# Cross-attention and routed experts on one core: queries placed by transfers, expert choice a turn later, row sends split, and the weighted sum moved behind the key/value projection

**Trace summary.** One profiled execution on the slowest core, in us unless ns is written; L12 is line 12 of the kernel. 1 busy time (PEld: TensorE's weight loads), 2 busy tenths in 40 slices (PEclk: granted clock), 3 DMA queues, 4 the chain that ended last, 5 costly groups with the idle time before them and its releaser, 6 DMA issues.

```text
span 537.6 us, 14646 instructions
## 1 busy us (share of the span) xinstructions
PE 435.5 (81%) x4120; PEld 390.2 (73%) x4120; DVE 413.3 (77%) x1359; ACT 320.1 (60%) x934; POOL 303.4 (56%) x531
## 2 busy tenths in 40 slices
PE   1879899899999999999999861499999999999100
PEld 1668778787877887788878651399999999998000
DVE  7448998999999999999998965176777776766384
ACT  5367778777876787777777620265656666565000
POOL 6634377777777777777776646134445443544200
PEclk9879999999999999999999985599999999999655
DMA  7231442222222222223231114524344343431599
GB/s 225 65 113 43 132 142 75 81 79 80 78 75 82 75 84 74 85 65 89 68 95 53 51 41 129 148 73 131 116 124 130 116 128 119 122 116 60 182 404 351
DMA packets 49559, 60.51 MB, mean 113 GB/s; under 512 B 7615, under 2 KB 43082, under 8 KB 49482
## 3 DMA queue, kind: packets, MB, share of 16 engines
q1 hardware_dynamic: 38026, 38.00, 24.3%
q0 software_dynamic: 6528, 16.86, 9.1%
q10 hardware_dynamic: 4928, 4.72, 2.5%
HBM read 32.86 MB, written 23.27 MB: 104 GB/s over the span
## 4 chain that ended last, share of the span: by engine, by line
PE 68%; DVE 13%; DMA 5%; issue 5%; POOL 3%; SPq 3%; ACT 2%; POOLq 0%; DVEq 0%; ACTq 0%
PE bank L1117 13%; PE bank L1118 11%; PE bank L1119 11%; PE bank L1335 4%; DMA we_l<-expert_out 4%; PE bank L1125 3%; PE bank L1177 3%; PE bank L1231 2%; PE bank L1227 2%; PE bank L1229 2%; PE bank L1228 2%; PE bank L1150 2%; DVE late L835 2%; PE bank L1364 2%; PE bank L1365 2%
## 5 line engine op out<-in xcount | busy, mean ns | idle before, releaser
L527 POOL DMA_INDIRECT expert_out<-probs,late x72 | 70.0, 972 | 93.1 <-ACT probs L720 92.0
L457 POOL DMA_INDIRECT sorted_rows<-row,place_i x64 | 65.9, 1030 | 36.2 <-POOL row L451 25.3
L564 ACT CAST qp_h<-bank 32x256 f16<-32x256 f32 x128 | 46.4, 363 | 31.4 <-PE bank L1150 29.0
L841 DVE TENSOR_TENSOR qp_l<-bank,qp_h 32x256 f16<-32x256 f32 x128 | 52.9, 413 | 4.9 <-ACT qp_h L564 1.9
L1117 PE MATMUL bank<-we_h,xt_h 128*128 x144 | 53.6, 372 | 0.1
L1075 DVE SCALAR_TENSOR_TENSOR probs<-xn,late,bank 128x128 f32<-128x128 f32 x72 | 25.0, 348 | 35.6 <-ACT xn L708 35.6
L708 ACT ACTIVATE xn<-bank 128x176 f32<-128x176 f32 x72 | 22.8, 317 | 42.0 <-PE bank L1119 42.0
L1118 PE MATMUL bank<-we_l,xt_h 128*128 x144 | 47.2, 328 | 0.0
L1119 PE MATMUL bank<-we_h,xt_l 128*128 x144 | 47.1, 327 | 0.0
L1067 DVE TENSOR_TENSOR xt_l<-bank,xt_h 128x256 fp32r<-128x256 f32 x72 | 30.6, 425 | 20.3 <-ACT xt_h L702 16.1
L1335 PE MATMUL bank<-ident,late 128*128 128x128 f32 x144 | 30.7, 296 | 17.4 <-DMA late<-sorted_rows 15.7
(11 more groups left out here) (199 smaller groups left out, 1602.5 us busy)
## 6 DMA issues: line engine op xcount, KB each, us to landing
late<-sorted_rows SPq DMA_DIRECT2D x72, 129.0 KB, 2.1
we_f<-w_exp SPq DMA_DIRECT2D x32, 152.0 KB, 2.4
v_bd<-v_sb SPq DMA_DIRECT2D x128, 34.0 KB, 1.9
ctx_in<-ctx_t SPq DMA_DIRECT2D x32, 128.0 KB, 2.3
we_h<-expert_out SPq DMA_DIRECT2D x8, 512.0 KB, 6.8
we_l<-expert_out SPq DMA_DIRECT2D x8, 512.0 KB, 15.5
x<-x SPq DMA_DIRECT2D x3, 1024.0 KB, 5.8
out<-we_h ACTq DMA_DIRECT2D x8, 256.0 KB, 13.0
```

Source lines behind the costliest of these rows:

```text
L457: pool.indirect_dma_start(sorted_rows, bass.IndirectOffsetOnAxis(ap=place_i[:, t.slot // 2, k, t.par:t.par + 1], axis=0), row[:, k, t.slot ...
L527: pool.indirect_dma_start(expert_out, bass.IndirectOffsetOnAxis(ap=hs[:, r, D:D + 1].bitcast(U32), axis=0), y_sb[:, r % YRING, :], None, b ...
L564: act.copy(q_part(qp_h, t, g), q_bank(g)).then_inc(S["q_h_ready"], 1)
L841: dve.tensor_tensor(q_part(qp_l, t, g), q_bank(g), q_part(qp_h, t, g), ALU.subtract).then_inc(S["q_l_ready"], 1)
```

**Timings so far.**

- Time, median of 3 runs: 540.49 us (539.53 to 540.74)
- Profiled execution, its own time: 539.4 us
- Its span in the trace: 537.6 us
- Busy: PE / DVE / ACT / POOL: 81% / 77% / 60% / 56%
- PE busy, 200 to 320 us (attention, full pipeline): 107.64 of 120.00 us
- DVE busy, 200 to 320 us: 105.99 of 120.00 us
- Granted TensorE clock, 200 to 320 us: 0.99 of full speed

**Task.**

```python
# x, ctx: 64 x 64 x 256.  h = layernorm(x)
q = rms_norm(linear(h, q_w, q_b), norm_q_w)            # 16 heads of 16
k = rms_norm(linear(ctx, k_img_w, k_img_b), norm_k_img_w)
v = linear(ctx, v_img_w, v_img_b)
x = x + linear(softmax(q k^T / 4) v, o_w, o_b)          # the text part of the context is empty here
h = layernorm(x)
probs = softmax(h @ gate_w.T); topw, sel = top_k(probs, 2); topw /= sum(topw)
for each expert e: y_e = (silu(g_e) * u_e) @ w2_e.T     # g_e, u_e = split(h @ w1_e.T), 8 experts, inner width 176
out = x + sum over the two chosen experts of topw * y_e
```

**Change tried.** Four parts. (1) The two parts of the queries are no longer written to their blocks by four small copies on ACT (L564) and four small subtractions on DVE (L841) a tile; one copy and one subtraction over 128 partitions write a small buffer, and four transfers on SP's queue place it. The new layout keeps two heads of one batch element apart, so `score_max` has 16 matmuls with 64 stationary columns instead of 8 with 128. (2) `choose` moves from the end of even turns to the middle of odd turns, and the row counts and `route` follow one turn later. (3) The two row sends of a tile are issued in two turns, with semaphores of their own. (4) On PE, `tr_q` and `weigh` (probabilities times values) move behind `project_kv`; on DVE, `q_lo` moves ahead of `normalise` and the statistics of the coming tile behind it. The pipeline has one turn more at its end.

```diff
-LAST = NT + 6
+LAST = NT + 7
-    qp_h = sb("qp_h", [P, 2, NB, KC, NQ, L], F16)
-    qp_l = sb("qp_l", [P, 2, NB, KC, NQ, L], F16)
+    qp = sb("qp", [P, 2, NQ, 2, KC, NB, L], F16)
+    q_hl = sb("q_hl", [P, 2, D], F16)
...
+        def spread_q(t):
+            need_alone(sp, sp_passed, S["q_l_ready"], t.n + 1)
+            need_alone(sp, sp_passed, S["scored"], t.n - 1)
...
+            for g in range(NQ):
+                part = slice(g * 2 * HD, (g + 1) * 2 * HD)
+                sp.dma_start(qp[part, t.par, g, :, :, :, :].rearrange("p n c b l -> p (n c b l)"),
+                             q_hl[part, :, :].rearrange("p n x -> p (n x)")).then_inc(q_spread[t.par], 16)
...
         def turn(j, s):                                  # SP
+            if Tile(j, s - 1).live:
+                spread_q(Tile(j, s - 1))
...
-            if Tile(j, s).live:
-                spread_v(Tile(j, s))
+            if Tile(j, s - 1).live:
+                spread_v(Tile(j, s - 1))
...
         def turn(j, s):                                  # POOL
             if Tile(j, s + 1).live:
                 ctx_lo(Tile(j, s + 1))
+            if Tile(j, s - 7).live:
+                send(Tile(j, s - 7), 1)
...
             if Tile(j, s - 6).live:
-                send(Tile(j, s - 6))
+                set_ids(Tile(j, s - 6))
+                send(Tile(j, s - 6), 0)
...
         def q_hi(t):                                     # ACT
-            for g in range(NQ):
-                act.copy(q_part(qp_h, t, g), q_bank(g)).then_inc(S["q_h_ready"], 1)
+            act.copy(q_hl[:, 0, :], kq_bank[:, 0:D]).then_inc(S["q_h_ready"], 1)
...
         def q_lo(t):                                     # DVE
-            for g in range(NQ):
-                dve.tensor_tensor(q_part(qp_l, t, g), q_bank(g), q_part(qp_h, t, g), ALU.subtract
-                                  ).then_inc(S["q_l_ready"], 1)
+            dve.tensor_tensor(q_hl[:, 1, :], kq_bank[:, 0:D], q_hl[:, 0, :], ALU.subtract
+                              ).then_inc(S["q_l_ready"], 1)
...
         def turn(j, s):                                  # DVE
             if tile(2).live:
                 find_max(tile(2))
-            if ahead:
-                n = j * SKEW + s + 2 if isinstance(j, int) else None
-                ln1_stats(ahead, {2: x_second, 8: x_third, 9: x_rest}.get(n))
-            if tile(2).live:
                 neg_max_hi(tile(2))
             if tile(3).live:
                 invert_sums(tile(3))
             if tile(2).live:
                 neg_max_lo(tile(2))
+            if tile(1).live:
+                q_lo(tile(1))
             if tile(3).live:
                 normalise(tile(3))
             if ahead:
+                n = j * SKEW + s + 2 if isinstance(j, int) else None
+                ln1_stats(ahead, {2: x_second, 8: x_third, 9: x_rest}.get(n))
                 ln1_mean(ahead)
-            if tile(1).live:
-                q_lo(tile(1))
             if tile(4).live:
                 ln2_norm(tile(4))
             if tile(3).live:
                 att_lo(tile(3))
             if s % 2 == 1 and tile(5).live:
-                route(tile(5), tile(4), (s - 5) // 2 % 2)
+                a = tile(5)
+                a.first = isinstance(j, int) and a.n == 0
+                choose(a, tile(4), (s - 5) // 2 % 2)
+            if s % 2 == 0 and tile(6).live:
+                route(tile(6), tile(5), (s - 6) // 2 % 2)
...
             if tile(3).live:
                 residual(tile(3))
-            if s % 2 == 0 and tile(4).live:
-                a = tile(4)
-                a.first = isinstance(j, int) and a.n == 0
-                choose(a, tile(3), (s - 4) // 2 % 2)
...
         def score_max(t):                                # PE
-            pe.wait_ge(S["q_h_ready"], NQ * t.n + NQ)
+            pe.wait_ge(q_spread[t.par], (t.twins + 1) * 16 * NQ)
...
-                        ins = pe.matmul(score_bank[:, at:at + P], flat(qp_h[:, t.par, b, c, 2 * gh:2 * gh + 2, :]),
-                                        flat(kp[:, t.par, 0, b, c, :, :]), start=True, stop=True)
+                        for m in range(2):
+                            ins = pe.matmul(score_bank[m * L:(m + 1) * L, at:at + P], qp[:, t.par, 2 * gh + m, 0, c, b, :],
+                                            flat(kp[:, t.par, 0, b, c, :, :]), start=True, stop=True)
...
         def turn(j, s):                                  # PE; tr_k, tr_x, score_max stand ahead of this
-            if tile(3).live:
-                weigh(tile(3))
-            if tile(1).live:
-                tr_q(tile(1))
...
                 project_kv(t)
+            if tile(1).live:
+                tr_q(tile(1))
+            if tile(3).live:
+                weigh(tile(3))
             if tile(2).live:
                 t = tile(2)
                 t.first = static and i == 2
                 tr_max(t)
...
-            if s % 2 == 1 and tile(5).live:
-                count_rows(tile(5).pair, (s - 5) // 2 % 2, static and i == 5)
+            if s % 2 == 0 and tile(6).live:
+                count_rows(tile(6).pair, (s - 6) // 2 % 2, static and i == 6)
```

More of the change, by code:

```diff
@@ L224, in k_parts @@
         return kp[:, t.par, part].rearrange("p b c q l -> p (c q) b l")
[L226 to L231, removed]
     x_first, x_second, x_third, x_rest = sem("x_first"), sem("x_second"), sem("x_third"), sem("x_rest")
@@ L239, in build_in @@
     we_loaded = [sem(f"we_loaded{p}") for p in range(2)]
+    q_spread = [sem(f"q_spread{p}") for p in range(2)]
     v_spread = [sem(f"v_spread{p}") for p in range(2)]
-    row_sent = [sem(f"row_sent{s}") for s in range(SKEW)]
+    row_sent = [[sem(f"row_sent{k}_{s}") for s in range(SKEW)] for k in range(2)]
     pads_sent = sem("pads_sent")
@@ L327, in load_weights @@
             sp.dma_start(we_f[:, t.par, :], w_exp[bass.ds(t.n * P, P), :]).then_inc(we_loaded[t.par], 16)
+        def spread_q(t):
+            need_alone(sp, sp_passed, S["q_l_ready"], t.n + 1)
+            need_alone(sp, sp_passed, S["scored"], t.n - 1)
+            if t.n == 0:
+                sp.wait_ge(q_cleared, 1)
+            for g in range(NQ):
+                part = slice(g * 2 * HD, (g + 1) * 2 * HD)
+                sp.dma_start(qp[part, t.par, g, :, :, :, :].rearrange("p n c b l -> p (n c b l)"),
+                             q_hl[part, :, :].rearrange("p n x -> p (n x)")).then_inc(q_spread[t.par], 16)
         def spread_v(t):
@@ L368, in _ @@
         for s in range(SKEW):
-            sp.wait_ge(row_sent[s], 2 * 16 * (NT // SKEW))
+            for k in range(2):
+                sp.wait_ge(row_sent[k][s], 16 * (NT // SKEW))
         for r, at in enumerate(first_rows):
@@ L446, in weights, with set_ids @@
             pool.tensor_tensor(w[:, 1, :], e_gap[:, pp, :], w[:, 0, :], ALU.mult).then_inc(R["weight_set3"], 1)
-        def send(t):
+        def set_ids(t):
             need_alone(pool, pool_passed, S["row2_ready"], t.n + 1)
@@ L452, in send @@
                              ).then_inc(S["ids_set"], 1)
+        def send(t, k):
             need_alone(pool, pool_passed, S["ids_set"], t.n + 1)
@@ L455, in send @@
             need_alone(pool, pool_passed, R["weight_set3"], t.pair + 1)
[L456 to L460, removed]
+            pool.indirect_dma_start(
+                sorted_rows, bass.IndirectOffsetOnAxis(ap=place_i[:, t.slot // 2, k, t.par:t.par + 1], axis=0),
+                row[:, k, t.slot, :], None, bounds_check=ROWS - 1, oob_is_err=False
+            ).then_inc(row_sent[k][t.slot], 16)
         def turn(j, s):
@@ L518, in _ @@
         assert done[0] == SETUP_POOL, done[0]
-        for q in (qp_h, qp_l):
-            pool.memset(q[:, :, :, :, :, :].rearrange("p u b c g l -> p (u b c g l)").bitcast(F32), 0.0
-                        ).then_inc(q_cleared, 1)
+        pool.memset(qp[:, :, :, :, :, :, :].rearrange("p u g n c b l -> p (u g n c b l)").bitcast(F32), 0.0
+                    ).then_inc(q_cleared, 1)
         turns_sp(pool, turn)
@@ L559, in q_hi @@
             act.wait_ge(S["q_transposed"], t.n + 1)
-            if t.first:
-                act.wait_ge(q_cleared, 2)
-            need(act, S["scored"], t.n - 1)
-            for g in range(NQ):
-                act.copy(q_part(qp_h, t, g), q_bank(g)).then_inc(S["q_h_ready"], 1)
+            if t.n >= 1:
+                act.wait_ge(q_spread[1 - t.par], (t.n + 1) // 2 * 16 * NQ)
+            act.copy(q_hl[:, 0, :], kq_bank[:, 0:D]).then_inc(S["q_h_ready"], 1)
         def ctx_hi(t):
@@ L579, in row_copy @@
             if t.quads_ok:
-                act.wait_ge(row_sent[t.slot], t.quad * 32)
+                act.wait_ge(row_sent[1][t.slot], t.quad * 16)
             act.copy(row[:, 1, t.slot, 0:D], row[:, 0, t.slot, 0:D]).then_inc(S["row2_ready"], 1)
@@ L654, in turn @@
             if tile(1).live:
-                t = tile(1)
-                t.first = isinstance(j, int) and t.n == 0
-                q_hi(t)
+                q_hi(tile(1))
```

(24 more changed lines are left out.)

**Forecast.** The prediction took TensorE to set the pace in the attention stage, with one wait, at the query transpose. Its terms, -20 + 17 + 5 + 3 + 1 = +6 us, gave 546 us, with a range of 533 to 556 us.

**After the run.** New time over old: 1.0223, so slower.

The changed kernel takes 552.38 us (median of 4 runs, 548.82 to 553.47) against 540.12 us for the kernel before on the same chip: a ratio of 1.0223, 95% interval 1.0202 to 1.0244. It is 12.3 us slower. The profiled execution spans 550.0 us, against 537.6 us.

A forecast was written before the change was run, and what follows sets the result against it.

The forecast's parts named there:

- the removed wait: TensorE's query transpose waiting for the keys' low part on VectorE: 1.28 us in about 15.5 pairs of turns, 20 us gained.
- The wait at the transpose of the maxima: TensorE, behind the weighted sum: a new wait of about 0.55 us in each of 31 turns, 17 us lost.
- The shorter query copies: VectorE and ScalarE: the copies free both engines, which do not end last, so nothing was counted.
- The 16 matmuls with half the columns: First score product on TensorE: 0.45 us a turn if one after another, nothing if overlapped; 0.15 us taken, 5 us in all.
- The choice: Expert choice in odd turns: delays the residual and the next keys' low part, 0.2 us a pair, 3 us lost.
- the longer end: End of the routing: it gets longer, 1 us lost.
- The forecast's case for the other side: Halves overlap fully and the wait behind the weighted sum is only some 0.2 us a turn: about 528 us; faster 0.26.

**Why the prediction got the direction right and the size wrong.**

**The main cause.** The kernel became 12.3 us slower because the weighted sum was put behind the key/value projection on TensorE while VectorE's order still had the reciprocal of the sums, which needs the weighted sum, ahead of three pieces of work that do not: the low part of the maxima, the low part of the queries, and the statistics of the coming tile. VectorE stood idle for 0.4 to 0.8 us a turn at that reciprocal, and all three came late. Two runs show it from both ends. With only TensorE's order put back (weighted sum and query transpose ahead of the projection), all else of the change kept, the kernel took 536.86 us. With TensorE's order left as changed, and VectorE's reciprocal and normalisation put behind those three pieces of work, it took 537.43 us. The changed kernel took 552.38 us.

**The step that failed.** The forecast put a price on one piece of work behind VectorE's wait for the weighted sum, the low part of the maxima, and none on the two others, as it left VectorE and ScalarE out of the sum because they do not end last; and it took the removed wait as gained in its whole length. TensorE's timelines from 140 to 300 us, from start to start, show what came instead. The old wait was 0.64 us a turn, and it is gone. The new one at the transpose of the maxima is 0.39 us. But from the start of the output projection to that of the tokens' transposes, with the key transposes between them, it now takes 1.60 us where it took 1.37, and the first score product starts 0.51 us behind the start of the tokens' transposes where it started 0.22 us behind it (means of 17 turns). One turn before (tokens' transposes, first score product):

```profile
212.10 0.38 PE L1134 MATMUL bank<-ident,xn 128*128 128x128 f32 x2
212.32 0.61 PE L1165 MATMUL bank<-late,qp_h 128*128 128x128 f16 x8
```

and one after:

```profile
230.97 0.38 PE L1138 MATMUL bank<-ident,xn 128*128 128x128 f32 x2
231.48 0.64 PE L1170 MATMUL bank<-late,qp 128*64 128x128 f16 x16
```

Over 31 turns that is, as an estimate, 20 us gone and 12 + 7 + 9 us come; with the 2.3 us at the two ends it gives 10 of the 12.3 us, and the rest lies in differences of less than 0.1 us a turn. The 7 us were not in the forecast at all; the 9 us stand where 5 us were forecast, for the length of the product and not for its late start.

**Removing the wait of the query transpose was to give 20 us.** This wait, 11.5 us in nine waits between 140 and 300 us before, is gone from the trace after. So far the step held. But it was not worth its length even where nothing new stands against it: the two runs just named are 2 to 3 us faster than the kernel before, about 540 us, not 20. Their traces show two reasons. With TensorE's order put back, the waits have mostly moved: TensorE waits 6.9 us at the key transposes and 2.9 us at the query transposes in the same 160 us. The chain that ended last went through TensorE for 68% of the span in the kernel before; in this run GpSimd has 22% of it in place of 3%:

```profile
PE 68%; DVE 13%; DMA 5%; issue 5%; POOL 3%; SPq 3%; ACT 2%; POOLq 0%; DVEq 0%; ACTq 0%
PE 34%; POOL 22%; DVE 14%; issue 14%; ACT 6%; DMA 5%; SPq 3%; POOLq 1%; ACTq 0%; DVEq 0%
```

So by the chain a second path, of nearly the same length as the first, stood behind the choice. With VectorE's order mended instead, TensorE has only 0.7 us of waits left in those 160 us, and yet a turn takes 8.88 us against 8.97 before with its 0.64 us of waiting: TensorE's own way through a turn has become about half a microsecond longer. A part of that shows on TensorE's weight loads in this run, 140 to 300 us (total us, times, longest):

```profile
PEld bank L1170 <- issue: 4.6, 18, 0.4
PEld bank L1217 <- DVE att L875: 3.8, 16, 0.4
PEld bank L1182 <- issue: 3.0, 18, 0.2
```

The first loads of the first score product (L1170) and of the weighted sum (L1182), both with 64 columns, come (4.6 + 3.0) / 18 = 0.42 us a turn late, and neither has such a row in the kernel before. The transposes of the attention's result (L1217) now wait for the normalisation, which this run puts behind the three pieces of work. The Trainium skill, in "TensorEngine Tiling (Array Packing)", section "Key Properties", says that a change of the tiling mode, and not just of the tile, drains the engine. The trace agrees in that a 64-column load behind 128-column transposes comes 0.17 us late in this run's turns (3.0 us in 18 for the weighted sum); what such a load waits for, no run here shows. How much of the 0.42 us is lost in full was not tried.

**The wait at the transpose of the maxima was to cost 17 us.** It came, and was named with its reason: 0.39 us a turn where 0.55 us were forecast, 12 us by the trace. But it was priced as if TensorE's waits add up. With the low part of the maxima moved ahead of the reciprocal, so that this wait vanished whole, the kernel took 549.3 us, only 3.1 us less. The wait moved to the key transpose: 7.4 us in 17 waits, where the changed kernel had 0.2 us in one.

**The shorter query copies were counted for nothing, as ScalarE and VectorE do not end last.** This looked at the length of the work and not at what starts it. The copies are shorter, but what follows them on VectorE now started late. The statistics lay on the chain that ended last, by way of the roots on GpSimd and the key scale on ScalarE to the key transpose, seven times between 140 and 300 us. The query transfers lay on it twice, 3.17 us in one of these turns from the last one's issue to its landing ahead of the first score product; but without any query transfer the turns took 9.28 us against 9.30, so they do not set the time alone. With the queries' low part moved ahead of the reciprocal, which lets the statistics start earlier as well, the kernel took 546.19 us. All three pieces moved together gave 15 us. The statistics were not moved alone, nor any two of the three together, so the share of each stays open.

VectorE's behaviour agrees with the Trainium skill, "PSUM — Partial Sum Buffer", section "Engine vs sequencer instructions", which calls the queues of ScalarE, VectorE and GpSimd strictly first in, first out: in the changed kernel the subtraction of the queries started right behind the 0.76 us of idle time that the reciprocal spent on the weighted sum, of which it reads nothing.

**The 16 matmuls with half the columns were to cost 5 us.** Alone in the kernel before, where the weighted sum follows them at once, they cost nothing that can be measured: 539.11 us, ratio 1.0001 (0.9983 to 1.0019). By the chain the 16 took 0.57 us, where the 8 whole ones took 0.45, and the weighted sum behind them took 0.91 us instead of 1.05. That agrees with the Trainium skill, "TensorE: Matmul & The Clock Gate", section "The mechanism", by which matmuls in different tiles of the array overlap: one after the other they would have taken 0.90 us. In the changed kernel the cost is not their length but their late start, 5.8 us in 17 loads or 0.34 us a turn, and it is the same 5.8 us in 17 without the query transfers. About half of it came with the halves alone (2.8 us in 17 loads); in the run with VectorE's order mended it is 0.17 us in the turns whose key transposes start on time and 0.34 us in those where they start late. So the other half goes with the late key transposes; why is not shown.

**The choice was to cost 3 us in the odd turns, and the longer end 1 us.** The first is not seen in the changed kernel: no wait for the keys' low part is left. The end behind the last transpose of the maxima grew by 1.3 us, as forecast; another 1.0 us ahead of the first was not in the sum.

**In sum:** some 6 us slower were forecast and 12.3 measured. The place of the new wait was right; what else hung on the weighted sum, and what the removed wait was worth, was not. That the direction came out right is in part luck: the removed wait and the new one alone made -20 + 17 = -3 us in the forecast, and the terms that turned the sign, for the halves and the choice, did not come as they were argued. The forecast's case for the other side, about 528 us, adds up by its own terms to about 531 us (540.5 - 20 + 6 + 3 + 1).

**What to carry to other kernels.**

When a piece of work moves later on one engine, go through the in-order queue of every engine that waits for it: what stands behind that wait is delayed too, whether it needs the result or not, and each such piece can start a path of its own. Where several paths of nearly the same length hang on one wait, taking away a single one can give little, as TensorE's wait may show up elsewhere: here it gave 3.1 us for the maxima alone and 15 us for all three pieces. Move the waiting instruction behind the work that doesn't need it. A wait in the trace is worth its length only if nothing else is ready to take its place; so before you book it as a gain, look for the path that would end last without it, and look at what the new order does to the starts of the engine's own work.

**What the runs showed of the hardware that was not expected.**

Each of the four query transfers of 32 KB takes SyncE's queue about 0.6 us to issue, and the queue issues them one after another: in one turn all four took 2.46 us there. From a transfer's issue to its landing the median is 1.9 us.

```profile
235.91 2.46 SPq L330 DMA_DIRECT2D qp<-q_hl  x4
```

In the turn whose chain went through the transfers, the first was issued at 216.96 us and the last at 218.82 us; the last landed 3.17 us later, just ahead of the first score product at 222.09 us. From the first issue to the last landing that is 5.0 us, more than half of a turn of 9.3 us, for data of 128 KB.
